# The second mixture of experts computed by expert in gathered tiles of 256 rows, in place of every expert for every token

**Profile.** How to read it: one execution, slowest core, us unless ns; L and a number is a source line. 1 busy time by engine, 2 the same in 40 slices (tenths; PEclk the granted TensorE clock), 3 DMA queues, 4 the chain that set the end, 5 groups by cost and what they waited for, 6 DMA issues and landing times.

```text
span 3296.6 us, 49966 instructions
## 1 busy us (share of the span) xinstructions
PE 2966.7 (90%) x19680; PEld 2514.3 (76%) x19680; DVE 2169.4 (66%) x5623; ACT 1461.4 (44%) x2305; POOL 489.2 (15%) x246
## 2 busy tenths in 40 slices
PE   5899999999999999999998999989899998999977
PEld 4677777877777877777877778877777877777765
DVE  4467676676767667676676766667676676767655
ACT  3445454444544344354444544355454354445322
POOL 1211111011111011111011111011111011111000
PEclk8899899898999999899999999999999899999968
DMA  2000000000000000000000000000000000000000
GB/s 96 4 1 2 6 3 6 2 1 6 3 6 3 3 4 2 6 3 6 2 2 6 2 6 3 2 4 3 6 3 6 1 3 6 3 6 1 2 3 4
DMA packets 19400, 19.22 MB, mean 6 GB/s; under 512 B 1120, under 2 KB 17888, under 8 KB 19040
## 3 DMA queue, kind: packets, MB, share of 16 engines
q1 hardware_dynamic: 19168, 16.03, 1.5%
HBM read 11.84 MB, written 4.19 MB: 5 GB/s over the span
## 4 chain that ended last, share of the span: by engine, by line
PE 77%; DVE 10%; ACT 8%; issue 2%; POOL 2%; DMA 0%; SPq 0%; POOLq 0%; DVEq 0%; ACTq 0%
PE PS L480 26%; PE PS L560 14%; PE PS L738 11%; PE PS L546 5%; PE PS L532 5%; PE PS L645 4%; PE PS L580 4%; POOL prs L457 2%; PE PS L570 2%; PE PS L622 2%; PE PS L631 2%; DVE ss L944 1%; ACT arena L821 1%; ACT pT L772 1%; ACT arena L768 1%
## 5 line engine op out<-in xcount | busy, mean ns | idle before, releaser
L891 ACT ACTIVATE arena<-PS 128x512 f32<-128x512 f32 x400 | 238.5, 596 | 662.6 <-PE PS L480 662.2
L560 PEld LDWEIGHTS PS<-vx,pT 128*128 128x128 f32 x4096 | 493.2, 193 | 40.0 <-issue 20.5
L560 PE MATMUL PS<-vx,pT 128*128 128x65 f32 x4096 | 497.6, 275 | 4.8 <-DVE arena L966 3.3
L738 PE MATMUL PS<-WF,arena 128*128 128x128 f32 x3200 | 414.4, 279 | 3.3 <-DVE xr L1180 1.7
L452 POOL TENSOR_TENSOR rn<-ss,half_neg 128x16 f32<-128x16 f32 x128 | 375.3, 2950 | 277.3 <-DVE ss L945 277.3
L738 PEld LDWEIGHTS PS<-WF,arena 128*128 128x128 f32 x3200 | 384.3, 192 | 41.8 <-issue 29.2
L480 PE MATMUL PS<-xTh,WH 128*128 128x512 f32 x864 | 384.7, 445 | 26.1 <-DVE xTh L990 19.9
L1159 DVE SCALAR_TENSOR_TENSOR arena<-arena,PS 128x512 f32<-128x512 f32 x400 | 275.1, 688 | 200.7 <-ACT arena L891 197.5
L457 POOL TENSOR_TENSOR prs<-parg,half_neg 128x8 f32<-128x8 f32 (+1 forms) x64 | 74.6, 1166 | 2090.2 <-DVE parg L1047 969.8
L798 ACT ACTIVATE pT<-PS 128x1024 f32<-128x1024 f32 x256 | 258.4, 1021 | 278.0 <-PE PS L546 276.8
L1180 DVE SCALAR_TENSOR_TENSOR xr<-PS,comb,xr 128x128 f32<-128x128 f32 x1024 | 287.6, 343 | 109.3 <-PE PS L738 108.6
(11 more groups left out here) (150 smaller groups left out, 4595.4 us busy)
## 6 DMA issues: line engine op xcount, KB each, us to landing
xin<-in_x SPq DMA_DIRECT2D x32, 128.0 KB, 2.1
out_x<-xr SPq DMA_DIRECT2D x16, 256.0 KB, 2.3
arena<-in_wr SPq DMA_DIRECT2D x7, 512.0 KB, 6.3
WF<-in_wf SPq DMA_DIRECT2D x1, 2240.0 KB, 14.5
arena<-in_wr SPq DMA_DIRECT2D x2, 578.0 KB, 7.3
arena<-in_wr SPq DMA_DIRECT2D x1, 196.0 KB, 7.7
arena<-in_wr SPq DMA_DIRECT2D x1, 144.0 KB, 6.2
VEC<-in_vec SPq DMA_DIRECT2D x1, 128.0 KB, 3.3
```

The costliest lines, as they stand in the source:

```text
L560: last = pe.matmul(bank(A_OUT)[:, c0:c0 + DH + 1], pT[:, g % 3, e, kc, qc * P:qc * P + P], vx[:, kc, 2 * j + e, :], start=(kc == 0), stop= ...
L738: last = pe.matmul(bank(B_ONE)[:, t * P:t * P + P], hid[:, s % 4, t * P:t * P + P], WF[:, m.down_col(s):m.down_col(s) + D], start=(j == 0) ...
L891: act.activation(th[:, s % 2, :], bank(B_TWO), ACT.Tanh, scale=0.5).then_inc(m.th_ready.sem, 1)
```

**Starting point.**

| | before |
|---|---|
| time, median of 3 runs | 3298.8 us |
| time of the profiled execution | 3298.42 us |
| span of its profile | 3296.6 us |
| PE (TensorE) busy | 2966.7 us, 90% of the span |
| weight loads of PE | 2514.3 us, 76% |
| DVE (VectorE) busy | 2169.4 us, 66% |
| ACT (ScalarE) busy | 1461.4 us, 44% |
| POOL (GpSimd) busy | 489.2 us, 15% |
| chain that ended last | PE 77%, DVE 10%, ACT 8%, issue 2%, POOL 2% |
| moved by DMA | 19.22 MB, 6 GB/s over the span |
| mean granted clock of TensorE | 0.948 of full speed |

**Reference program.**

```python
x = L0_attn_tokens                                    # (32, 256, 128)
x = x + _L0_attn_ref(_layernorm(x), ...)              # 16 heads of 64, tanh-clamped scores
x = x + _L0_ffn_ref(_layernorm(x), ...)               # 4-head attention, then 1 shared and 8 routed experts
x = x + _L1_attn_ref(_layernorm(x), ...)              # one head of 128
x = x + _L1_ffn_ref(_layernorm(x), Wr, W1, W2)        # the second mixture
def _L1_ffn_ref(x, Wr, W1, W2):                       # E, F, K = 8, 256, 2
    flat = x.reshape(-1, 128)
    logits = flat @ Wr.T
    weights, ids = jax.lax.top_k(logits, K)
    weights = jax.nn.softmax(weights, axis=-1)
    router_weights = jnp.zeros((N, E)).at[rows, ids].add(weights)
    h = jnp.einsum('nc,efc->nef', flat, W1)
    val, gate = h[..., :F], h[..., F:]
    expert_outputs = jnp.einsum('nef,ecf->nec', val * silu(gate), W2)
    return jnp.einsum('nec,ne->nc', expert_outputs, router_weights)
```

**Modification.** The second mixture no longer runs unit by unit. For each unit the router's two choices are kept, the place of each token among the rows of its expert is counted with two small matmuls (`m_rank`), and eight indirect DMAs of GpSimd write the unit's normed rows, two copies of each, to DRAM in the order of the experts (`m_scatter`). The units form groups of 5, 5, 4 and 2. When a group is complete, its rows are read back in tiles of 256 rows of one expert (27, 27, 23 and 15 tiles, 92 in all; the count covers the worst case, so some tiles hold rows of nothing); each tile also fetches its expert's weights, 128 rows of 5 KB, from a table in DRAM. A tile is turned, goes through gate, value and down product (`t_turn`, `t_up`, `t_down`), and is stored to DRAM. After all tiles of a group, eight indirect DMAs per unit gather the two results of each token (`m_gather`), and VectorE adds them to the residual, which was kept in DRAM (`m_combine`). These steps stand between the steps of the next group's units, in the slots marked "|"; those of the last group stand alone at the end. At the start the two row buffers (27,392 rows of 512 bytes each) are filled with zeros by DMA, and the split weights of the second mixture are written to the table by way of SBUF. The steps `m_up` and `m_down` of the second mixture fall away.

```diff
+GROUPS = (5, 5, 4, 2)
+FIRST_UNIT = [sum(GROUPS[:g]) for g in range(len(GROUPS))]
+GROUP_OF = [g for g, n in enumerate(GROUPS) for _ in range(n)]
+SLOTS = 256
+HALVES = SLOTS // P
+TILES = [n * 2 * N // SLOTS + E1 - 1 for n in GROUPS]
+FIRST_TILE = [sum(TILES[:g]) for g in range(len(GROUPS))]
+TILE = [(g, j) for g, n in enumerate(TILES) for j in range(n)]
+MOST_TILES = max(TILES)
+PER_EXPERT = max(GROUPS) * N
+LIVE = max(a + b for a, b in zip(GROUPS, GROUPS[1:]))
...
+REST = """
+    | a_values:10 | a_scores:13 | a_norm:0+ a_values:11 | a_scores:14 | a_values:12 | a_scores:15 | a_values:13 |
+    a_values:14 | a_centre:0+ | a_values:15 | a_turn:0+ a_turn_out:2 | a_turn_out:3 | a_out:1 b_norm+
+"""
...
+def group_steps(g):
+
+    n, first = TILES[g], FIRST_TILE[g]
+    out = [([("m_totals", (g,)), ("x_load", (first,)), ("w_load", (first,)), ("x_load", (first + 1,))], 1.0)]
+    for j in range(n + 1):
+        if j < n:
+            out.append(([("t_turn", (first + j,))], 0.6))
+        if j + 2 < n:
+            out.append(([("x_load", (first + j + 2,))], 0.1))
+        if j:
+            out.append(([("t_down", (first + j - 1,))], 1.0))
+        if j + 1 < n:
+            out.append(([("w_load", (first + j + 1,))], 0.1))
+        if j < n:
+            out.append(([("t_up", (first + j,))], 1.5))
+    units = range(FIRST_UNIT[g], FIRST_UNIT[g] + GROUPS[g])
+    for i in units:
+        if i > units[0]:
+            out.append(([("m_combine", (i - 1,))], 1.0))
+        out.append(([("m_gather", (i,))], 1.0))
+    out.append(([("m_combine", (units[-1],))], 1.0))
     return out
...
+def shares(parts, count):
+
+    total, out, done = sum(cost for _, cost in parts), [[] for _ in range(count)], 0.0
+    for part in parts:
+        out[min(count - 1, int((done + part[1] / 2) / total * count))].append(part)
+        done += part[1]
+    return out
+
+
...
+
+        XROWS = E1 * PER_EXPERT + MOST_TILES * SLOTS
+        table = nc.dram_tensor("expert_table", [E1 * P, 10 * D], F32, kind="Internal").ap()
+        xs_rows = [nc.dram_tensor(f"xs{p}", [XROWS, D], F32, kind="Internal").ap() for p in range(2)]
+        y_rows = [nc.dram_tensor(f"ys{p}", [MOST_TILES * SLOTS, D], F32, kind="Internal").ap() for p in range(2)]
+        kept = nc.dram_tensor("kept", [UNITS * P, T * D], F32, kind="Internal").ap()
...
+            sp.dma_start(table[:, 8 * D:10 * D], w2).then_inc(table_ready, 16)
+            sp.wait_ge(zeros_ready, 1)
+            zeros = WT[:, :, :].rearrange("p s c -> p (s c)")[:, 0:2048]
+            for p in range(2):
+                for r in range(0, XROWS, 16 * P):
+                    rows = min(16 * P, XROWS - r)
+                    sp.dma_start(xs_rows[p][r:r + rows, :].rearrange("(p r) d -> p (r d)", p=P),
+                                 zeros[:, 0:rows]).then_inc(rows_zero, 16)
...
+                if e >= 0:
+                    rows = slice(2 * e * P, (2 * e + 2) * P)
+                    for part, c0 in ((part_hi, 0), (part_lo, 4 * D)):
+                        sp.dma_start(table[rows, c0:c0 + 4 * D].rearrange("(e p) c -> p e c", p=P),
+                                     part.rearrange("p (e c) -> p e c", e=2)).then_inc(table_ready, 16)
+                if e + 2 < len(EXPERTS):
...
+            def t_down(q):
+                g, j = TILE[q]
+                sp.wait_ge(t_out.sem, t_out.at(q, 1))
+                sp.dma_start(y_rows[g % 2][SLOTS * j:SLOTS * (j + 1), :].rearrange("(p r) d -> p (r d)", p=P),
+                             y_out[:, q % 2, :]).then_inc(t_stored[q % 2], 16)
+
+            def m_gather(i):
+                if i:
+                    sp.wait_ge(x_stored.sem, x_stored.at(i, 0))
+                sp.wait_ge(x_kept.sem, x_kept.at(i + 1, 0))
+                sp.dma_start(x_back[:, :, :], kept_u[i]).then_inc(x_again.sem, 16)
+
+            def m_combine(i):
+                sp.wait_ge(m1.combined.sem, m1.combined.at(i, 1))
+                sp.dma_start(out_u[i], x_back[:, :, :]).then_inc(x_stored.sem, 16)
+
...
+            def m_scatter(i):
+
+                pool.wait_ge(m1.placed.sem, m1.placed.at(i, 1))
+                if i == 0:
+                    pool.wait_ge(rows_zero, 16 * 2 * -(-XROWS // (16 * P)))
+                for n in range(2):
+                    for t in range(T):
+                        pool.indirect_dma_start(
+                            out=xs_rows[GROUP_OF[i] % 2], out_offset=bass.IndirectOffsetOnAxis(ap=placed[:, n, t:t + 1], axis=0),
+                            in_=xm[:, t, :], in_offset=None).then_inc(m1.scattered.sem, 16)
+
+            def w_load(q):
+
+                if q == 0:
+                    pool.wait_ge(table_ready, 16 * (1 + 2 * len(EXPERTS)))
+                if q >= 2:
+                    pool.wait_ge(t_y.sem, t_y.at(q - 2, 1))
+                j = TILE[q][1]
+                pool.indirect_dma_start(
+                    out=WT[:, q % 2, :], out_offset=None, in_=table,
+                    in_offset=bass.IndirectOffsetOnAxis(ap=w_index[:, j:j + 1], axis=0)).then_inc(t_w[q % 2], 16)
+
+            def x_load(q):
+
+                g, j = TILE[q]
+                if j == 0:
+                    pool.wait_ge(m1.indexed.sem, m1.indexed.at(g, 1))
+                    pool.wait_ge(m1.scattered.sem, m1.scattered.at(FIRST_UNIT[g] + GROUPS[g], 0))
+                if q >= 3:
+                    pool.wait_ge(t_turned.sem, t_turned.at(q - 3, 1))
+                pool.indirect_dma_start(
+                    out=xs_in[:, q % 3, :], out_offset=None,
+                    in_=xs_rows[g % 2].rearrange("(a r) d -> a (r d)", r=HALVES),
+                    in_offset=bass.IndirectOffsetOnAxis(ap=x_index[:, j:j + 1], axis=0)).then_inc(t_x[q % 3], 16)
+
+            def m_gather(i):
+
+                g = GROUP_OF[i]
+                pool.wait_ge(m1.fetch_placed.sem, m1.fetch_placed.at(i, 1))
+                if i:
+                    pool.wait_ge(m1.combined.sem, m1.combined.at(i, 0))
+                if i == FIRST_UNIT[g]:
+                    for p in range(2):
+                        pool.wait_ge(t_stored[p], stores_of(p, FIRST_TILE[g] + TILES[g]))
+                for n in range(2):
+                    for t in range(T):
+                        pool.indirect_dma_start(
+                            out=y_in[:, n, t, :], out_offset=None, in_=y_rows[g % 2],
+                            in_offset=bass.IndirectOffsetOnAxis(ap=fetched[:, i % 2, n, t:t + 1], axis=0))\
+                            .then_inc(m1.gathered.sem, 16)
+
...
+            def m_rank(i):
+
+                pe.wait_ge(m1.counted.sem, m1.counted.at(i, 1))
+                pe.wait_ge(m1.logits_read.sem, m1.logits_read.at(i, 1))
+                rank = bank(B_ONE, T * 8)
+                pe.matmul(rank, upper[:, :], both_hot[:, :, :].rearrange("p t e -> p (t e)"), start=True, stop=False)
+                pe.matmul(rank, ones[:, :], before[:, 0:T, :].rearrange("p t e -> p (t e)"), start=False, stop=True)\
+                  .then_inc(m1.rank_psum.sem, 1)
+                drained[B_ONE] = (m1.rank_read.sem, m1.rank_read.at(i, 1))
+                drained[B_TWO] = (l_oT.sem, l_oT.at(i, 1))
+                drained[B_TWO + 1] = (l_oT.sem, l_oT.at(i, 1))
...
+            def t_turn(q):
+                pe.wait_ge(t_x[q % 3], 16 * (q // 3 + 1))
+                bank_free(B_ONE)
+                for c in range(HALVES):
+                    last = pe.transpose(bank(B_ONE)[:, c * P:c * P + P], xs_in[:, q % 3, c * D:c * D + D], ident[:, :])
+                last.then_inc(t_turned.sem, 1)
+                drained[B_ONE] = (t_xl.sem, t_xl.at(q, 1))
+
+            def t_part(q, dst, col):
+
+                hi = WT[:, q % 2, col:col + D].bitcast(F32R)
+                lo = WT[:, q % 2, 4 * D + col:5 * D + col].bitcast(F32R)
+                return split_mm(dst, tTh[:, q % 2, :], tTl[:, q % 2, :], hi, lo, True)
+
+            def t_up(q):
+
+                pe.wait_ge(t_w[q % 2], 16 * (q // 2 + 1))
+                pe.wait_ge(t_xl.sem, t_xl.at(q, 1))
+                bank_free(B_TWO)
+                for j in range(J1):
+                    last = t_part(q, bank(B_TWO)[:, j * SLOTS:(j + 1) * SLOTS], j * D)
+                last.then_inc(t_gate.sem, 1)
+                bank_free(B_TWO + 1)
+                for j in range(J1):
+                    last = t_part(q, bank(B_TWO + 1)[:, j * SLOTS:(j + 1) * SLOTS], (J1 + j) * D)
+                last.then_inc(t_value.sem, 1)
+                drained[B_TWO] = (t_gated.sem, t_gated.at(q, 1))
+                drained[B_TWO + 1] = (t_hid.sem, t_hid.at(q, 1))
+
+            def t_down(q):
+
+                pe.wait_ge(t_hid.sem, t_hid.at(q, 1))
+                bank_free(B_ONE)
+                for c in range(HALVES):
+                    for j in range(J1):
+                        h0, w0 = j * SLOTS + c * P, (8 + j) * D
+                        last = pe.matmul(bank(B_ONE)[:, c * P:c * P + P], t_hid_buf[:, q % 2, h0:h0 + P],
```

(151 more changed lines are left out.)

448 lines of the change are left out of this document (303 added, 145 removed).

**Estimate beforehand.** TensorE was taken to bound the kernel: PE loses about 470 us, giving 2829 us; given back are about 100 us at the end, 20 zero filling, 40 gathers, 30 idle PE, so 3019, predicted 3020 us, range 2860 to 3190.

**Effect.** New time over old: 1.0932, so slower.

The kernel became slower: 3608.77 us, the median of 4 runs (3594.46 to 3636.88), against 3301.69 us before. The ratio is 1.0932, 95% interval 1.0849 to 1.1015.

The account below looks back on a forecast made before the run.

Parts of the forecast that it names:

- the busy times of its groups, 903 us: Second mixture's removed matmuls on TensorE: 638 us of 512-column matmuls and 265 us of down products, together 903 us.
- 30 us for PE idling there: First group's attention steps, without filler work beside them, leave PE idle: 30 us.
- 4.6 us of PE: Each of 92 tiles: 3.2 us matmuls, 1.0 us down products, some 0.35 us turning; 423 us in all.
- a floor of 260 to 270 ns: Tile matmuls of 256 columns: weight loading sets a least time near 260 to 270 ns, 3.2 us a tile.
- the 470 of the forecast: Whole kernel: PE loses about 470 us after removals and additions, which alone gives 2829 us.
- 40 us outside the end there: Gathers followed by their combine one slot later: VectorE waits for eight indirect DMAs, 40 us outside the end.
- Fetches were charged only to the last group: Waiting for weights was counted in the 9 us for each of the last group's 15 tiles.
- The strongest way to be slower in the forecast: GpSimd's indirect DMAs make every tile wait for weights, about 10 us more each, ending near 3940 us; slower: 0.06.
- the size of the start: Kernel start: filling 28 MB with zeros takes 65 us at 430 GB/s and holds up the table's pieces: 20 us.
- 15 times 9 us and 60 us more: Kernel end: 15 tiles alone at 9 us each, some 60 us for last scatter, gathers and combines; net about 100 us.
- 623 in the forecast: All additions: tiles 423 us, ranks and totals 10, end 100, zero filling 20, gathers 40, idle PE 30.

**Why the prediction was wrong.**

The forecast was 3020 us, faster; the kernel took 3608.77 us against 3301.69. The main cause, measured piece by piece: the dense second mixture was worth only 388 us where it stood, and the routed path that replaces it costs 696 us. Taking parts away one after another, in ratios to the kernel before times 3298 us:

| part | measured by | us |
|---|---|---|
| dense products removed | kernel before without them: ratio 0.8821 | -389 |
| routing, zero filling, later start and end | changed kernel without tiles and gathers: 0.8973 | +50 |
| the tiles' own steps (92) | the same with tiles, but fetches only for the first: 0.9956 | +324 |
| fetching rows and weights for each tile | changed kernel without gathers: 1.0301 | +114 |
| gathers and combines | changed kernel: 1.0932 | +208 |
| sum | | +307 |

The pieces were taken in this order; another order would share them out differently, and the intervals of the ratios leave 10 to 30 us in each line (27 us by that of the changed kernel alone).

**The step that failed first: the dense work was priced by adding the busy times of its groups, 903 us, and all of it was taken to be on the path.** It was worth 389, and that one term is 514 of the 589 us between forecast and result. Matmuls follow one another before the earlier one has ended, so a 512-column matmul shows 0.39 us and the next starts after 0.23. The kernel before, in a dense stretch at full clock (start us, us):

```profile
510.06 0.40 PE L480 MATMUL PS<-xTl,WH 128*128 128x512 f32 x1
510.30 0.39 PE L480 MATMUL PS<-xTh,WH 128*128 128x512 f32 x1
510.53 0.39 PE L480 MATMUL PS<-xTh,WL 128*128 128x512 f32 x1
510.76 0.39 PE L480 MATMUL PS<-xTl,WH 128*128 128x512 f32 x1
```

Three groups that alternate each count their own 0.39 us, and their sum counts most of the time twice. By the distances between starts (0.23 to 0.34 us for 512 columns, 0.11 for an instruction of the down product) the dense products held PE for about 620 us, so this explains some 280 us of the 514. The Trainium skill, page "TensorE: Matmul & The Clock Gate", section "Wait — 56ns, not 53.3ns?", gives 215.7 ns from start to start for 512 columns at full clock and 426.7 at half; this trace agrees roughly, with 0.23 us here and 0.42 to 0.43 us at half clock in the changed kernel:

```profile
1523.93 0.63 PE L723 MATMUL PS<-WH,xTl_a 128*128 128x512 f32 x1
1524.35 0.63 PE L723 MATMUL PS<-WH,xTh_a 128*128 128x512 f32 x1
1524.78 0.63 PE L723 MATMUL PS<-WL,xTh_a 128*128 128x512 f32 x1
```

**The saved PE time was also not all path time.** With the dense products left out of the kernel before, PE's busy time fell by 423 us (2966.7 to 2543.3) and not by 620, and the kernel by 388, 24 us a unit. What stayed ran slower: the mean clock fell from 0.948 to 0.874, and the 4096 matmuls of 65 columns of the first attention, for one, were busy 559.6 us instead of 497.6. The dense matmuls filled PE where attention waits for ScalarE and VectorE, and with them PE stood at its full clock, 2.4 GHz (1.00 in all of the stretch of 70.5 us behind the second router). Without them the same attention steps took 40.1 us at a mean clock of 0.87 in one unit and 55.4 at 0.60 in another: part of what the removal frees is paid back at the half clock, 1.2 GHz. In the changed kernel the first four units, which have no tiles beside them, all fell into the long form, 55.8 us. The forecast had 30 us for PE idling there; the four took 15 us each more than the 40.9 us of the kernel without tiles, and their passes as a whole 738 us instead of 690, so 48 us in all. The size of this term was not far off, but its reason was wrong: PE was not idle, it was busy 51.31 of 55.90 us, at a clock of 0.60. With 78 useless matmuls put into each of these stretches they took 52.0 to 57.9 us at 0.88 to 1.00, but the kernel did not get faster by it: with these and others beside the tiles it took 3685.28 us. What decides which length such a stretch takes, no run shows.

**A tile was priced at 4.6 us of PE, with a floor of 260 to 270 ns for a matmul of 256 columns.** That floor came from the 259 ns that the profile shows for a matmul of 8 columns; these overlap in the same way and start 0.11 us apart at full clock. Those of 256 columns start 0.12 us apart at full clock in the changed kernel, a line with x2 being two of them, and the eight of a down product 0.11:

```profile
1471.07 0.40 PE L723 MATMUL PS<-tTh,WT 128*128 128x256 f32 x2
1471.31 0.28 PE L723 MATMUL PS<-tTl,WT 128*128 128x256 f32 x1
1471.43 0.40 PE L723 MATMUL PS<-tTh,WT 128*128 128x256 f32 x2
...
1510.64 1.06 PE L1046 MATMUL PS<-WT,t_hid_buf 128*128 128x128 f32 x8
1511.54 1.04 PE L813 MATMUL PS<-ident,arena 128*128 128x128 f32 x8
```

PE's part of a tile is thus about 2.6 us (12 times 0.12, eight down matmuls at 0.11, two transposes at 0.11). What a tile cost was 3.5 us without its fetch (324 us over 92): PE waited 112 us in 79 places, 1.2 us a tile, for VectorE to split the rows just turned, because the down product uses the same PSUM bank, and the last group's tiles had nothing beside them. PE's part and this wait come to 3.8 us against the 3.5 measured, so they account for the price, but no run took the wait away. With its fetch a tile cost 4.8 us, close to the 4.6 of the forecast by luck: too much for PE, and nothing for the waits of the first three groups. Price against price, dense 389 us and tiles' own 324 us, the smaller arithmetic saves 65 us, not the 470 of the forecast.

**Of what was added, the gathers missed the forecast by most: 40 us outside the end there, 185 us measured (208 in all, 23 of them at the end).** That VectorE waits for eight indirect DMAs was seen; that gather, combine and the next unit's places form one serial chain of 15 us a unit for all 16 units, was not. VectorE issues in order, so the attention of the next unit waited too: without the gathers two stretches fell from 123.6 and 130.3 us to 64.9 and 65.9.

**Fetches were charged only to the last group; with them the kernel took 114 us more, 1.2 us a tile.** PE waited 46 us for weights and 58 us in four places for the first rows of a group, up to 15 us each. Of these 15 us, 12 passed before the fetch started, with the eight scatters ahead of it, and in the three stretches where later groups start lie 48 of the 114 us. The strongest way to be slower in the forecast, fetches that hold up every tile by 10 us, named one of the right parts at eight times its size.

**Right was** the size of the start (20 us forecast, 26 us by the traces, with zeros written at 426 GB/s). The end was taken too long: behind the last unit's second router the changed kernel takes 145.6 us, the kernel before without its dense products 9.0, so 137 us are added there, where the forecast had 15 times 9 us and 60 us more. Without the gathers a tile of the last group cost 6.7 us (122.8 us less the 23.0 of the kernel without tiles, over 15). All that was added came to 696 us against 623 in the forecast: too little for the gathers and the fetches, too much for the end and for PE's part of a tile, errors that partly cancelled.

**What to carry to other kernels.**

Price work that is to be removed by a kernel without it: here 903 us of summed busy times, about 620 us by the distances between starts, were worth 388 us, and that one run bounds every replacement in the same order of steps. Dense work can be cheaper than its own PE time where PE's clock stays full with it (1.00) and not without it (0.60 to 0.87). A sparse replacement has to be priced with its fetches, its gathers and the waits of engines that issue in order: here 4.8 us a tile and 13 us a unit for gathers. The Trainium skill, page "DMA: Bandwidth & Descriptors", section "Rules for kernel authors", says to issue a DMA early and wait on its semaphore late; this trace shows the price of the opposite, a combine one slot behind its gather, with 190 us of waiting at 16 combines.

**What the hardware showed that was not expected.**

A stretch of the same attention steps took 40 us in some units and 55 us in others of one execution, with the granted clock (0.87 or 0.60), although PE is busy for about nine tenths of it in both (35.59 of 40.10 us and 50.89 of 55.40). Busy time times clock is 31.0 and 30.5 us, so it is the same work at another clock. A busy PE in the profile is thus no sign of the full clock. With 78 dense matmuls spread over the same stretch the clock was 0.88 and 1.00 and the stretch at most 2 us longer than its long form. An indirect DMA of GpSimd for 128 rows cost 0.95 us of the engine and started 1.26 us after the one before it, whether it moved rows of 512 bytes or of 5 KB.
